# A perceiver layer on one core: the first stage's loads, one-hots, PSUM banks and instruction order rewritten

## The edit

x is loaded in two sets: tiles 0, 1 and 2 ahead of `w_in`, the other five behind it; `g_res` is issued behind one tile in place of four. The square roots and scales are taken once for each set. The one-hots of the cell's row go from one VectorE instruction to sixteen on GpSimd. Embeddings 5 to 8 get banks of their own where these come free earlier. Gains and scales of the context go tile by tile, and the order of the stage on every engine is written anew; the arithmetic is the same.

```diff
-EMBED_BANKS = (5, 6, 0, 7)
+EMBED_BANKS = (5, 6, 0, 7, 1, 2, 5, 7)
+ROOT_SETS = ((0, 1, 2), (4, 5, 6, 3, 7))
+SET_COLS = (slice(0, 3), slice(3, NT))
...
-            for i in range(0, NT, 2):
+            for i in (0, 2):
                 sp.dma_start(x_res[:, i, :], x_rows[:, i, :]).then_inc(x_loaded[i], 16)
             sp.dma_start(w_in_sb[:], w_in.rearrange("(j p) d -> p j d", p=P)).then_inc(w_in_loaded, 16)
+            for i in ROOT_SETS[1]:
+                sp.dma_start(x_res[:, i, :], x_rows[:, i, :]).then_inc(x_loaded[i], 16)
...
-            for i in range(1, NT, 2):
-                act.dma_start(x_res[:, i, :], x_rows[:, i, :]).then_inc(x_loaded[i], 16)
+            act.dma_start(x_res[:, 1, :], x_rows[:, 1, :]).then_inc(x_loaded[1], 16)
             act.dma_start(g_res_col[:], g_res.rearrange("(k p) -> p k", p=P), allow_slow_non_contiguous=True).then_inc(g_res_loaded, 16)
...
+            pool.wait_ge(cells_ready, 1)
+            for h in range(16):
+                pool.tensor_scalar(oh_hi[:, :, h], cell_hi[:], float(h), None, ALU.is_equal).then_inc(rows_hot, 1)
...
-            dve.tensor_tensor(oh_hi[:], cell_hi[:].unsqueeze(2).to_broadcast([P, B * NJ, 16]),
-                              iota16[:].unsqueeze(1).to_broadcast([P, B * NJ, 16]), ALU.is_equal).then_inc(onehots, 1)
...
+            for i in ROOT_SETS[0]:
+                stats_in(i)
+            first_roots(0)
...
-            for k in range(DC):
-                keep_w_inT_lo(k)
+            stats_in(4)
+            keep_w_inT_lo(0)
+            stats_in(5)
+            keep_w_inT_lo(1)
+            keep_w_inT_lo(2)
+            keep_w_inT_lo(3)
             keep_hnT_lo(0)
             onehot_lo(0)
...
-                if n >= 4:
-                    pe.wait_ge(x1_ready, n - 3)
+                if n in (4, 5):
+                    pe.wait_ge(scanned, n - 3)
+                elif n >= 6:
+                    pe.wait_ge(x1_ready, (1, 4)[n - 6])
...
-            depool(1)
+            spread_rows(1)
             embed(4)
             turn_h(6)
-            depool(2)
             embed(5)
             turn_h(7)
+            depool(1)
+            depool(2)
+            embed(6)
             depool(3)
             depool(4)
+            embed(7)
             turn_xn(0)
+            turn_xn(1)
             depool(5)
-            turn_xn(1)
-            embed(6)
             turn_xn(2)
-            embed(7)
+            depool(6)
             turn_xn(3)
-            depool(6)
             turn_xn(4)
             depool(7)
             turn_xn(5)
```

More of the change, by code:

```diff
@@ L149, in perceiver_layer @@
         cell_lo = place("cell_lo", [P, B * NJ], I32, BIG + 123 * K)
-        plug = place("plug", [P, B, L], F32, BIG + 103 * K)
-        ones_f = place("ones_f", [P, L], F32, BIG + 107 * K)
-        gap = place("gap", [P, 2, L], F32, BIG + 109 * K)
+        gap = place("gap", [P, 2, L], F32, BIG + 103 * K)
+        plug = place("plug", [P, B, L], F32, BIG + 107 * K)
+        ones_f = place("ones_f", [P, L], F32, BIG + 111 * K)
         blocks = place("blocks", [16, B, 16, 32], BF16, BIG + 113 * K)
@@ L292, in perceiver_layer @@
             sem(n) for n in ("var_ready", "rooted", "scales_ready", "normed", "xb_ready"))
+        cells_ready, rows_hot = sem("cells_ready"), sem("rows_hot")
         scanned, plug_ready, marked = sem("scanned"), sem("plug_ready"), sem("marked")
@@ L536, in _, with gain_ctx @@
             pool.tensor_scalar(s_far[:], s_col[:], FAR, None, ALU.mult).then_inc(consts2, 1)
[L538 to L543, removed]
+            def gain_ctx(i):
+                pool.wait_ge(ctx_loaded[i // LT], 16)
+                pool.tensor_tensor(out=patches[:, i, :], in0=ctx_sb[:, i, 0:D], in1=g_init_row[:],
+                                   op=ALU.mult).then_inc(ctx_gained, 1)
             def root_ctx(b):
@@ L556, in add_b_in, with add_b_out @@
                 pool.tensor_tensor(out=x_res[:, i, :], in0=x_res[:, i, :], in1=b_in_row[:], op=ALU.add).then_inc(xb_ready, 1)
[L558 to L572, removed]
+            def add_b_out(n):
+                i = ORDER[n]
                 pool.wait_ge(x1_ready, n + 1)
@@ L577, in _, with scale_xn @@
                                    op=ALU.add).then_inc(xo_ready, 1)
+            def scale_xn(n):
+                scale_rows(ORDER[n], (att_var, n + 1), att_scale)
+            pool.wait_ge(cells_ready, 1)
+            for h in range(16):
+                pool.tensor_scalar(oh_hi[:, :, h], cell_hi[:], float(h), None, ALU.is_equal).then_inc(rows_hot, 1)
+            pool.wait_ge(rows_loaded, 32)
+            gain_ctx(0)
+            add_b_in(0)
+            gain_ctx(1)
+            root_ctx(0)
+            gain_ctx(2)
+            gain_ctx(3)
+            add_b_in(1)
+            gain_ctx(4)
+            gain_ctx(5)
+            add_b_in(2)
+            add_b_in(3)
+            gain_ctx(6)
+            gain_ctx(7)
+            root_ctx(1)
+            add_b_in(4)
+            scale_xn(0)
+            add_b_in(5)
+            add_b_in(6)
+            scale_xn(1)
+            pool.wait_ge(cols_loaded, 48)
+            add_b_out(0)
+            scale_xn(2)
+            add_b_out(1)
+            scale_xn(3)
+            scale_xn(4)
+            add_b_out(2)
+            add_b_in(7)
+            scale_xn(5)
+            for n in range(3, NT):
+                add_b_out(n)
             for n in range(B * NWIN * DC):
@@ L701, in _ @@
             act.dma_start(lens_i[:], lens_in.rearrange("b (p j) -> p b j", p=P)).then_inc(lens_loaded, 16)
-            for i in range(1, NT, 2):
-                act.dma_start(x_res[:, i, :], x_rows[:, i, :]).then_inc(x_loaded[i], 16)
+            act.dma_start(x_res[:, 1, :], x_rows[:, 1, :]).then_inc(x_loaded[1], 16)
             act.dma_start(g_res_col[:], g_res.rearrange("(k p) -> p k", p=P), allow_slow_non_contiguous=True).then_inc(g_res_loaded, 16)
-            act.wait_ge(var_ready, 1)
-            act.activation(sd[:], var_eps[:], ACT.Sqrt).then_inc(rooted, 1)
+            def root_rows(n):
+                cols = SET_COLS[n // 2]
+                act.wait_ge(var_ready, n + 1)
+                act.activation(sd[:, cols], var_eps[:, cols], ACT.Sqrt).then_inc(rooted, 1)
             def keep_w_inT_hi(k):
@@ L713, in norm_row @@
             def norm_row(n):
+                act.wait_ge(scales_ready, 1 if ORDER[n] in ROOT_SETS[0] else 2)
                 if n >= 2:
@@ L716, in norm_row @@
                 i = ORDER[n]
-                act.activation(hn[:, n % 2, :], x_res[:, i, :], ACT.Identity, bias=row_shift[:, i:i + 1],
-                               scale=row_scale[:, i:i + 1]).then_inc(normed, 1)
+                c = (ROOT_SETS[0] + ROOT_SETS[1]).index(i)
+                act.activation(hn[:, n % 2, :], x_res[:, i, :], ACT.Identity, bias=row_shift[:, c:c + 1],
+                               scale=row_scale[:, c:c + 1]).then_inc(normed, 1)
             def sum_ctx(n):
@@ L725, in sum_ctx, with scale_ctx @@
                 act.activation(squares[:], ctx_sb[:, n, :], ACT.Square, accum_out=ctx_ss[:, n:n + 1]).then_inc(ctx_summed, 1)
[L727 to L732, removed]
+            def scale_ctx(n):
+                i = ORDER[n]
+                act.wait_ge(ctx_scale, i // LT + 1)
+                act.wait_ge(ctx_gained, i + 1)
+                act.activation(patches[:, i, :], patches[:, i, :], ACT.Copy,
+                               scale=ctx_rs[:, i:i + 1]).then_inc(patches_ready, 1)
             def split_wq(k):
@@ L767, in exp_gap_of @@
                                scale=-DT).then_inc(decay_ready, 1)
[L769 to L825, removed]
             def keep_xnT(m):
@@ L831, in keep_xnT, with norm_xn @@
                                ACT.Copy).then_inc(xnT_hi_ready, 1)
-            for m in range(B * AT):
+            def norm_xn(m):
                 i = ORDER[m]
@@ L841, in _ @@
                                scale=rstd[:, i:i + 1]).then_inc(xn_ready, 1)
[L842 to L846, removed]
+            root_rows(0)
+            root_rows(1)
+            norm_row(0)
+            act.wait_ge(g_res_loaded, 16)
+            keep_w_inT_hi(0)
+            norm_row(1)
+            keep_hnT_hi(0)
+            keep_w_inT_hi(1)
+            keep_w_inT_hi(2)
+            keep_w_inT_hi(3)
+            norm_row(2)
+            keep_hnT_hi(1)
+            sum_ctx(0)
+            sum_ctx(1)
+            sum_ctx(2)
+            keep_hnT_hi(2)
+            root_rows(2)
+            root_rows(3)
+            act.wait_ge(consts, 6)
+            act.activation(exp_first[:], lnb[:], ACT.Exp)
+            sum_ctx(3)
+            norm_row(3)
+            norm_row(4)
+            scale_ctx(0)
+            sum_ctx(4)
+            sum_ctx(5)
+            keep_hnT_hi(3)
+            keep_plug(0)
+            act.wait_ge(consts2, 7)
+            mark_late(0)
+            norm_row(5)
+            sum_ctx(6)
+            scale_ctx(1)
+            exp_gap_of(0)
+            keep_hnT_hi(4)
```

(160 more changed lines are left out.)

## What the kernel has to compute

```python
def _L0_xattn_ref(embeds, patch_embeds, patch_lens, W_in, b_in, g_res, g_init):
    h = rmsnorm(embeds, g_res)
    h = jnp.einsum('bld,ed->ble', h, W_in) + b_in
    h_patch = rmsnorm(patch_embeds, g_init)
    return _hnet_depool(h, h_patch, patch_lens)

# _hnet_depool, cut
bidx = jnp.cumsum(patch_lens, axis=1) - 1
boundary_mask = boundary_mask.at[jnp.arange(bsz)[:, None], bidx].set(1)
_, s = jax.lax.associative_scan(comb, (a_b, u), axis=1)
plug = jnp.clip(jnp.cumsum(boundary_mask, axis=1) - 1, 0, plen - 1)
return depool[jnp.arange(bsz)[:, None], plug] + h

x = x + _L0_xattn_ref(_layernorm(x, axis=-1), ctx_2048, mask_BxS2_if0, ...)   # x (2, 512, 512), ctx (2, 8192, 1024)
x = x + _L0_attn_ref(_layernorm(x, axis=-1), ...)
x = x + _L0_ffn_ref(_layernorm(x, axis=-1), ...)
```

## Baseline

| what | value |
|---|---|
| median of three runs | 536.4 us (536.33 to 538.04) |
| the profiled execution's own time | 535.99 us |
| its span in the profile | 534.1 us |
| TensorE matmul busy | 462.6 us (87%) |
| VectorE busy | 325.5 us (61%) |
| ScalarE busy | 202.9 us (38%) |
| GpSimd busy | 145.3 us (27%) |
| first matmul of the attention's projections | at 87.63 us |

### One profiled run, no edit

The page is one execution under the profiler, slowest core; times in us unless marked ns, Lnnn a source line. Parts: engine busy times, 40 slices in busy tenths (PEclk is TensorE's granted clock), DMA queues, the critical chain, the costliest instruction groups (busy, mean ns, idle before and its releaser), DMA issues.

```text
span 534.1 us, 10040 instructions
## 1 busy us (share of the span) xinstructions
PE 462.6 (87%) x3130; PEld 361.0 (68%) x3131; DVE 325.5 (61%) x455; ACT 202.9 (38%) x240; POOL 145.3 (27%) x197
## 2 busy tenths in 40 slices
PE   1695988999998999987239999999999999999971
PEld 1572666778775555776227787878888888888860
DVE  6846585784784777786856566767426666366320
ACT  1859473201104555334014445454114445253110
POOL 1565385000000222332030122233323435222111
PEclk9797899999999999999559999999999999999996
DMA  8960004000000000175445798887945697588520
GB/s 301 404 246 2 0 1 158 1 0 1 1 1 1 3 2 1 64 229 190 168 137 193 224 266 261 253 274 238 317 110 151 223 305 258 172 240 266 156 47 13
DMA packets 32715, 78.51 MB, mean 147 GB/s; under 512 B 5152, under 2 KB 5152, under 8 KB 32672
## 3 DMA queue, kind: packets, MB, share of 16 engines
q1 hardware_dynamic: 26960, 67.40, 36.0%
q0 software_dynamic: 4336, 9.44, 8.7%
q10 hardware_dynamic: 1376, 1.12, 0.6%
HBM read 69.29 MB, written 9.44 MB: 147 GB/s over the span
## 4 chain that ended last, share of the span: by engine, by line
PE 62%; DVE 12%; ACT 11%; DMA 6%; issue 4%; POOL 1%; SPq 1%; ACTq 1%; DVEq 0%; POOLq 0%
PE head_banks L1741 17%; PE bank L1723 16%; ACT probsT L877 6%; DVE neg_max L1166 4%; PE head_banks L1572 3%; PE head_banks L1598 3%; PE bank L1558 3%; DVE w_lo L1191 3%; DMA w_raw<-in_L_ffn_W_dram 3%; PE head_banks L1753 3%; PE bank L1547 2%; PE bank L1460 2%; PE bank L1449 2%; DMA g_res_col<-in_L_xattn_g_res_dram 2%; PE head_banks L1449 2%
## 5 line engine op out<-in xcount | busy, mean ns | idle before, releaser
L1191 DVE TENSOR_TENSOR w_lo<-w_raw,w_hi 128x2048 f32 (+1 forms) x32 | 72.6, 2293 | 21.9 <-ACT w_hi L888 21.5
L888 ACT ACTIVATE w_hi<-w_raw 128x2048 f32 (+1 forms) x32 | 60.5, 1912 | 12.9 <-DMA w_raw<-in_L_ffn_W_dram 7.7
L1723 PE MATMUL bank<-w_hi,xT_hi 128*128 (+1 forms) x152 | 62.0, 408 | 2.4 <-DVE xT_lo L1334 1.4
L1741 PE MATMUL head_banks<-w_hi,hT_hi 128*128 x152 | 61.1, 402 | 3.1 <-DVE hT_lo L1348 3.1
L1723 PE MATMUL bank<-w_lo,xT_hi 128*128 (+1 forms) x152 | 60.1, 395 | 0.0
L1741 PE MATMUL head_banks<-w_hi,hT_lo 128*128 x152 | 59.5, 391 | 0.0
L1741 PE MATMUL head_banks<-w_lo,hT_hi 128*128 x152 | 59.2, 390 | 0.0
L1166 DVE TENSOR_REDUCE neg_max<-head_banks 128x8 f32<-128x2048 f32 x16 | 36.7, 2292 | 19.5 <-PE head_banks L1572 19.5
L1723 PE MATMUL bank<-w_hi,xT_lo 128*128 (+1 forms) x152 | 47.4, 393 | 0.0
L581 POOL TENSOR_TENSOR oT_lo<-o_f,oT_hi 128x256 fp32r<-128x256 f32 x16 | 11.7, 732 | 122.1 <-DVE oT_hi L1203 122.1
L1348 DVE SCALAR_TENSOR_TENSOR hT_lo<-head_banks,hT_hi 128x512 fp32r<-128x512 f32 x38 | 24.5, 686 | 33.4 <-ACT hT_hi L910 33.4
(11 more groups left out here) (265 smaller groups left out, 924.0 us busy)
## 6 DMA issues: line engine op xcount, KB each, us to landing
w_raw<-in_L_ffn_W_dram SPq DMA_DIRECT2D x34, 1024.0 KB, 6.2
b_row<-in_L_ffn_b_dram SPq DMA_DIRECT2D x20, 512.0 KB, 5.2
b_row<-in_L_ffn_b_dram SPq DMA_DIRECT2D x20, 256.0 KB, 4.9
ctx_sb<-in_ctx_dram SPq DMA_DIRECT2D x2, 2048.0 KB, 16.4
wq_raw<-in_L_attn_w_qkv_dram SPq DMA_DIRECT2D x4, 768.0 KB, 16.8
out_dram<-x_res SPq DMA_DIRECT2D x8, 256.0 KB, 4.7
x_rows<-x SPq DMA_DIRECT2D x8, 256.0 KB, 3.2
x_res<-in_x_dram SPq DMA_DIRECT2D x4, 256.0 KB, 3.9
```

The lines of the kernel that those rows point to most:

```text
L888: act.activation(w_hi[:, bass.ds(base + q * QCOLS, QCOLS)], w_raw[:, q % 2, :], ACT.Copy).then_inc(hi_split, 1)
L1191: dve.tensor_tensor(w_lo[:, bass.ds(base + q * QCOLS, QCOLS)], w_raw[:, q % 2, :], w_hi[:, bass.ds(base + q * QCOLS, QCOLS)].bitcast(F32), ...
L1723: last = pe.matmul(banks[a], x_part[:, k, :], w[:, bass.ds(s + k * H + a * 512, 512)], start=(k == 0 and x_part is xT_hi and w is w_hi), s ...
L1741: last = pe.matmul(banks[4], h_part[:, k, :], w[:, bass.ds(s + DC * H + k * D, D)], start=(k == 0 and h_part is hT_hi and w is w_hi), stop ...
```

## Forecast, written ahead of the run

TensorE was taken to carry the first stage's chain, with gaps and below full clock, up to the projections at 87.63 us; what follows only shifts. 6 + 7 - 3 = 10 us less gave 526.4 us, between 518 and 534.

## On the chip

Change in run time: -1.5%.

The changed kernel takes 529.03 us (median of four runs, 526.19 to 530.02), the kernel before 537.22 us (536.33 to 539.19) beside it: a ratio of 0.9846, 95% interval 0.9818 to 0.9874, so 1.5% faster. The profiled execution took 526.19 us, the shortest of the four, with a span of 524.1 us.

The account below looks back on a forecast made before the run.

Parts of the forecast that it names:

- The first term: Before the first embedding: earlier `g_res`, fewer statistics tiles and one-hots off VectorE start it at about 16 us, 6 earlier.
- The strongest way to the other side: Sixteen GpSimd one-hots at 1.6 us each delay hit counts, decays and context gains by 11 us: about 541 us; slower 0.11.
- The second term: At embedding 5: new banks remove its 4.14 us wait and part of the low clock, some 3 us: 7 us more.
- what ends last next: Behind the earlier TensorE: context sums, plug and decays end last, so about half the 7 us returns, 3 in the sum.
- the wait for the attention's first row: Before the attention: TensorE's wait of 1.85 us for `xn` was left unchanged.
- The low clock at the first embeddings: At the first embeddings: TensorE's clock will be low again, as in 20 to 30 us before.

Follow-up runs that it names:

- Two moves in ScalarE's order: Old kernel with new banks; sixth tile's normalized row and first decay before a context sum, two attention weight splits behind attention's first normalized row: 528.57 us, ratio 0.9867.

## Review

### Why the prediction held in its time and not in its terms

**The time.** 526.4 us was forecast, with a range from 518 to 534; 529.03 us were measured. Against runs of the old kernel on the same chip it is 8.2 us less (537.22 to 529.03), where 10 us had been forecast. The first stage, up to the attention's projections, ends 9.45 us earlier (78.18 in place of 87.63 us). The main cause is the new banks with the new order of instructions: the changed kernel with the row one-hots back on VectorE and x loaded as before, which keeps these, took 528.13 us, a ratio of 0.9870 (0.9826 to 0.9914), which is the whole change's 0.9846 within the intervals.

**The first term failed: 6 us from an earlier first embedding.** The first embedding (TensorE's first product of x by `w_in`) did start earlier, at 16.76 us in place of 21.88, close to the 16 that were estimated. But nothing of it reached the next step, the hit counts, which need the one-hots. TensorE stood 6.38 us for the row one-hots, and the hit counts began at 27.72 us, against 27.12 before: -0.6 us in place of +6. The step that failed was to take it as a plain gain that the one-hots leave VectorE. They left it for GpSimd, which needs 17.6 us for sixteen instructions where VectorE needed 2.28 us for one. With the one-hots put back on VectorE alone the new kernel took 522.31 us (0.9765 of the old one, 0.9727 to 0.9803), and its projections began at 71.95 us, 6.2 us earlier. In the stage that is the size of the lost term; in the whole time it is some 4 us by the two ratios.

**The loads were worth it only without the GpSimd one-hots.** With x loaded in the old order and the one-hots left on GpSimd the projections began at 77.69 us, against 78.18 with the new loads: no gain from the new loads. With the one-hots and the loads both put back they began at 77.54 us, so with the one-hots on VectorE the new loads are worth 5.6 us of the stage (77.54 against 71.95). Of these, 3.4 are the later first embedding; another 1.2 is a wait for one-hots that took longer on VectorE beside GpSimd's work. Two chains end at the same hit count, and whichever ends last sets it.

**The strongest way to the other side was the right mechanism at a smaller price.** It had sixteen one-hots at 1.6 us, 25 us in all, with the decays and gains 11 us later and a time of 541 us. Each one-hot took 1.10 us on average, 17.6 us in all. They ended at 27.67 us, close to where the old hit counts had begun, so they ate the early start and no more. The gains of the context did begin 8.9 us later (27.75 in place of 18.82 us), and ScalarE stood 7.8 us for the context's scales; TensorE still had embeddings to do in that time.

**The second term was right for the banks and left out the order: 7 us from the banks and the clock, cut by 3 for what ends last next.** That makes 4 us. From the hit counts to the projections the old kernel needed 60.51 us and the new one 50.46: 10 us, from banks and order together. Its parts, counted from the hit counts:

- The new banks alone, put into the old kernel: 3.8 us (56.76 in place of 60.51), 532.93 us in all. The fifth embedding no longer waits 4.14 us for the first sum, and it takes 3.2 us in place of 5.3, with matmuls of 0.39 us in place of 0.63. About half of this came back, as forecast, but not where the forecast had put it, in the context sums, `plug` and decays. TensorE waited 3.30 us in place of 1.85 for the attention's first normalized row, and the six depool passes behind that wait took 4.44 us in place of 2.74.
- Two moves in ScalarE's order on top of it: 3.9 us more (52.82), 528.57 us in all. The forecast left the wait for the attention's first row unchanged; that was wrong. It grew because TensorE came earlier and ScalarE was still splitting weights for 2.84 us; with the splits behind the row it went, and the granted clock from 60 to 70 us rose from 0.83 to 1.00.
- The rest of the change: 52.82 to 50.46, about 2.4 us, or 1.3 us (51.53) with the one-hots and loads put back. The times don't show it: 528.57 us with the banks and the two moves alone, 529.03 with everything. Which engine's order does it was not tried; one candidate is a wait of 2.10 us for a normalized row that is left with the two moves alone.

So the forecast put the new order, beyond the banks, at nothing, and it is worth 5 to 6 us of the stage.

**The low clock at the first embeddings held.** In both kernels most matmuls of the first embedding took 0.63 us, where later ones of the same form took 0.39. The granted clock from 20 to 30 us is 0.67, as forecast (0.66 before), but that window is no longer the first embedding's: TensorE is idle for most of it, and the clock was low again (0.50) from 28 to 31 us, behind that wait. With the one-hots on VectorE the window has 0.95.

The two errors, 6 us too many at the start and some 6 too few behind it, nearly cancelled, and that is luck. The total says little on the reasons here.

### What to carry to other kernels

Work that is moved off a busy engine has to be priced on the engine that gets it, per instruction and with that engine's queue behind it, and compared with the moment at which its result is needed. Where two chains meet at one instruction, an earlier start of one is worth nothing until the other is as early; undo each alone and both together to see which one holds. And a wait that is taken away is followed to the next instruction in order: the bank wait here turned into a longer wait for a row that ScalarE had queued behind weight splits.

### What the runs showed of the hardware that was not expected

GpSimd's price for a small elementwise instruction: 128 elements in each partition, int32 in and bf16 out at every sixteenth place, took 0.97 us (the median of the sixteen), while its two-input fp32 instruction on 512 elements took 1.26 us. Its shortest one-input fp32 instructions on 4 elements took 0.19 us in the same trace, so a fixed cost of that size does not explain it; whether the strided output or the types do was not tried. The Trainium skill, "GPSIMD Engine Reference", section "4.1 Engine selection", says that one-input elementwise work is roughly at line rate on GpSimd. These instructions do not agree with it: 0.97 us for 128 elements in each partition is 7.6 ns for each, and VectorE's one instruction, 2.28 us for 2048, is 1.1 ns for each.

One of the sixteen, at 16.17 us, took 3.11 us in place of 0.97. Its neighbour in time is VectorE's first column one-hot, here in VectorE's timeline of the changed kernel:

```profile
16.15 2.28 DVE L1113 TENSOR_TENSOR oh_lo<-cell_lo,iota 128x2048 bf16<-128x2048 int32 x1
```

Both began within 0.02 us of each other, and the excess of 2.14 us is nearly the length of VectorE's instruction. The Trainium skill, "SBUF — State Buffer", section "SBUF: two separate sides", says that VectorE with two SBUF inputs and a GpSimd instruction that reads SBUF share a port pair, which the first of them holds for its whole instruction while the other stands. This trace agrees: the GpSimd instruction ended 0.85 us behind VectorE's, so nearly all of its own 0.97 us ran only then.

It came again in other kernels. With x loaded as before one of the sixteen took 3.05 us, from 19.67 us on, beside the same VectorE instruction at 19.58 us. With the row one-hots on VectorE the first context gain took 2.42 us in place of 1.27 and ended 1.14 us behind VectorE's column one-hot:

```profile
18.45 2.29 DVE L1110 TENSOR_TENSOR oh_lo<-cell_lo,iota 128x2048 bf16<-128x2048 int32 x1
19.46 2.42 POOL L546 TENSOR_TENSOR patches<-ctx_sb,g_init_row 128x512 f32<-128x512 f32 x1 [16.05 <-DMA b_in_row<-in_L_xattn_b_in_dram]
```
